# B, C and gate rows through repeated, packed copies in memory; stores from ScalarE; B products on GpSimd

## The diff under test

Four things are done together.

1. **Layout in memory.** For every chunk the B and C rows are written as `COPIES` = 4 copies, each copy n by n with the row of B and the row of C side by side (4 KB together), and 4 KB of padding behind each copy. The gates are written in `GCOPIES` = 2 copies, with the expert order changed on VectorE (the product `cc`) so that the two rows which a partition needs are neighbours.
2. **Loads.** A B row and a C row come together in one buffer, loaded by four transfers of 32 partitions and 4 KB to a partition, one from each copy. They are issued when both scan n-4 and addition n-4 are done. Gate rows come in four transfers of 32 partitions in place of two of 64.
3. **Stores.** ScalarE issues the stores, right behind the activations that make the data (slots 16 and 27 of the chunk before). SP only waits for them to have landed.
4. **Products with B.** GpSimd makes all 16 per chunk, in odd slots, for the step two ahead (`LEAD`); VectorE's scan waits for them.

```diff
+    COPIES = 4
+    GCOPIES = 1 if COPIES == 1 else 2
+    PAD = 1024
-    bc_dram = nc.dram_tensor("bc_dram", (2 * N, T), F32).ap()
-    gate_dram = nc.dram_tensor("gate_dram", (E, T), F32).ap()
-    gate_pairs = gate_dram.rearrange("(s h) t -> h s t", h=2)
+    bc_dram = nc.dram_tensor("bc_dram", (NCH, COPIES, N * 2 * CT + PAD), F32).ap()
+    gate_dram = nc.dram_tensor("gate_dram", (NCH, GCOPIES, E * CT + PAD), F32).ap()
...
+        bc_rows = sb("bc_rows", [P, BUFS, 2, CT])
+        b_rows, c_rows = bc_rows[:, :, 0, :], bc_rows[:, :, 1, :]
...
             def rows(c, n, first):
                 j = n % BUFS
                 if n == 0:
-                    sp.wait_ge(bc_ready, c + 1)
-                    sp.dma_start(bc_dram[:, sl(c)], bc_all[:, sl(c)]).then_inc(bc_stored, 16)
-                    sp.wait_ge(bc_stored, 16 * (c + 1))
+                    sp.wait_ge(bc_stored, 32 * (c + 1))
...
-                sp.dma_start(b_rows[:, j, :], bc_dram[n:n + 1, sl(c)].broadcast_to([P, CT])).then_inc(b_loaded[j], 16)
...
-                sp.dma_start(c_rows[:, j, :], bc_dram[N + n:N + n + 1, sl(c)].broadcast_to([P, CT])).then_inc(c_loaded[j], 16)
-
-            def gates_out(c):
...
+                for r in range(COPIES):
+                    part = slice(r * P // COPIES, (r + 1) * P // COPIES)
+                    sp.dma_start(bc_rows[part, j, :, :], bc_rows_of(c)[r:r + 1, n].broadcast_to([P // COPIES, 2, CT])
+                                 ).then_inc(b_loaded[j], 16)
             def gates_in(c, i):
...
+                if i == 0:
+                    sp.wait_ge(gate_stored, 16 * (c + 1))
                 wait(sp, gated_done, 2 * (k - SBUFS + 1))
                 for half in range(2):
+                    for r in range(GCOPIES):
+                        part = slice(half * I + r * I // GCOPIES, half * I + (r + 1) * I // GCOPIES)
+                        row = half * PAIRS + 2 * i
+                        sp.dma_start(gate_rows[part, j, :, :],
+                                     gate_rows_of(c)[r:r + 1, row:row + 2].broadcast_to([I // GCOPIES, 2, CT])
...
# GpSimd
+            def inject(c, n):
+                if n >= N:
+                    c, n = c + 1, n - N
+                if c < NCH and n in B_POOL:
+                    b = b_rows[:, n % BUFS, :]
+                    if n < LEAD:
+                        pool.wait_ge(dtx_ready, c + 1)
+                    pool.wait_ge(b_loaded[n % BUFS], 16 * COPIES * (c * (N // BUFS) + n // BUFS + 1))
+                    g.tensor_tensor(b, dtx_all[:, sl(c)], b, ALU.mult).then_inc(dbp_done, 1)
             def main(c, slot):
                 n = slot // 2 - 1
+                if slot % 2 == 1 and slot < 2 * N:
+                    inject(c, slot // 2 + LEAD)
...
# ScalarE, slot 16, behind bc_all; and slot 27, behind gate
+                    for w in range(2):
+                        act_e.dma_start(bc_rows_of(pc)[:, :, w, :].rearrange("r n t -> n r t"),
+                                        bc_all[w * N:(w + 1) * N, sl(pc)].unsqueeze(1).broadcast_to([N, COPIES, CT])
+                                        ).then_inc(bc_stored, 16)
...
+                    act_e.dma_start(gate_rows_of(pc).rearrange("r e t -> e r t"),
+                                    gate[:, :].unsqueeze(1).broadcast_to([E, GCOPIES, CT])).then_inc(gate_stored, 16)
```

More of the change, by code:

```diff
@@ L73, in layer_program, with bc_rows_of, gate_rows_of @@
     kept = nc.dram_tensor("rest_kept_dram", (P, T), F32).ap()
-    bc_dram = nc.dram_tensor("bc_dram", (2 * N, T), F32).ap()
-    gate_dram = nc.dram_tensor("gate_dram", (E, T), F32).ap()
-    gate_pairs = gate_dram.rearrange("(s h) t -> h s t", h=2)
+    bc_dram = nc.dram_tensor("bc_dram", (NCH, COPIES, N * 2 * CT + PAD), F32).ap()
+    gate_dram = nc.dram_tensor("gate_dram", (NCH, GCOPIES, E * CT + PAD), F32).ap()
+    def bc_rows_of(c):
+        return bc_dram[c][:, 0:N * 2 * CT].rearrange("r (n w t) -> r n w t", n=N, w=2)
+    def gate_rows_of(c):
+        return gate_dram[c][:, 0:E * CT].rearrange("r (e t) -> r e t", e=E)
     def col(v):
@@ L131, in layer_program @@
         gate_rows = sb("gate_rows", [P, SBUFS, 2, CT])
-        b_rows, c_rows = sb("b_rows", [P, BUFS, CT]), sb("c_rows", [P, BUFS, CT])
+        bc_rows = sb("bc_rows", [P, BUFS, 2, CT])
+        b_rows, c_rows = bc_rows[:, :, 0, :], bc_rows[:, :, 1, :]
         hsq = sb("hsq", [P, 2, CT], BF16)
@@ L198, in layer_program @@
             sem("up_done"), sem("gated_done"), sem("relu_done"), sem("sq_done"), sem("down_done"))
-        tanh_done, exp_done, db_done, scan_done = (
-            sem("tanh_done"), sem("exp_done"), sem("db_done"), sem("scan_done"))
+        tanh_done, exp_done, db_done, dbp_done, scan_done = (
+            sem("tanh_done"), sem("exp_done"), sem("db_done"), sem("dbp_done"), sem("scan_done"))
         ym_done, yacc_done, carry_done, hsq_done, norm_done = (
@@ L207, in layer_program @@
         b_loaded = [sem(f"b_loaded{j}") for j in range(BUFS)]
-        c_loaded = [sem(f"c_loaded{j}") for j in range(BUFS)]
         ot_ready, ot_done, res_ready, gmax_done = (
@@ L239, in par @@
             return bass.ds((c % 2) * CT, CT)
+        B_POOL = [n for n in range(N)]
+        LEAD = 2
         DVE_PREP = 21
@@ L316, in rows @@
                 if n == 0:
-                    sp.wait_ge(bc_ready, c + 1)
-                    alone(sp)
-                    sp.dma_start(bc_dram[:, sl(c)], bc_all[:, sl(c)]).then_inc(bc_stored, 16)
-                    sp.wait_ge(bc_stored, 16 * (c + 1))
+                    sp.wait_ge(bc_stored, 32 * (c + 1))
                     alone(sp)
@@ L342, in gates_in @@
                 j = k % SBUFS
+                if i == 0:
+                    sp.wait_ge(gate_stored, 16 * (c + 1))
+                    alone(sp)
                 wait(sp, gated_done, 2 * (k - SBUFS + 1))
                 for half in range(2):
-                    sp.dma_start(gate_rows[half * I:(half + 1) * I, j, :, :],
-                                 gate_pairs[half:half + 1, 2 * i:2 * i + 2, sl(c)].broadcast_to([I, 2, CT])
-                                 ).then_inc(g_loaded[j], 16)
+                    for r in range(GCOPIES):
[3 more added lines that the diff above has]
+                                     gate_rows_of(c)[r:r + 1, row:row + 2].broadcast_to([I // GCOPIES, 2, CT])
+                                     ).then_inc(g_loaded[j], 16)
             def transfers(c, first, last):
@@ L357, in transfers @@
                     if n == 1:
-                        gates_out(c)
                         gates_in(c, 0)
@@ L491, in _ @@
                 prep(0, slot)
+            for n in range(LEAD):
+                inject(0, n)
             chunk(0, True, False)
@@ L567, in prep @@
                     a.activation(bc_all[:, sl(pc)], M[0:2 * N, :], ACT.Copy).then_inc(bc_ready, 1)
+                    act_e.wait_ge(bc_ready, pc + 1)
+                    alone(act_e)
+                    for w in range(2):
+                        act_e.dma_start(bc_rows_of(pc)[:, :, w, :].rearrange("r n t -> n r t"),
+                                        bc_all[w * N:(w + 1) * N, sl(pc)].unsqueeze(1).broadcast_to([N, COPIES, CT])
+                                        ).then_inc(bc_stored, 16)
                 if slot == 17:
@@ L580, in prep @@
                     a.activation(gate[:, :], M[0:E, :], ACT.Copy).then_inc(gate_ready, 1)
+                    act_e.wait_ge(gate_ready, pc + 1)
+                    alone(act_e)
+                    act_e.dma_start(gate_rows_of(pc).rearrange("r e t -> e r t"),
+                                    gate[:, :].unsqueeze(1).broadcast_to([E, GCOPIES, CT])).then_inc(gate_stored, 16)
             def main(c, slot):
@@ L794, in prep @@
                     wait(dve, ct_done, pc)
-                    ch.then(v.tensor_tensor(cc[:, :, :], picked[:, :, :], root[:, :, :], ALU.mult))
+                    ch.then(v.tensor_tensor(cc[:, :, :].rearrange("p k (h s) -> p k s h", h=2),
+                                            picked[:, :, :].rearrange("p k (s h) -> p k s h", h=2),
+                                            root[:, :, :].rearrange("p k (s h) -> p k s h", h=2), ALU.mult))
                 if slot == 24.5:
@@ L806, in mul @@
                 if slot % 2 == 0:
-                    dve.wait_ge(g_loaded[k // 2 % SBUFS], 32 * (k // 2 // SBUFS + 1))
+                    dve.wait_ge(g_loaded[k // 2 % SBUFS], 32 * GCOPIES * (k // 2 // SBUFS + 1))
                 dve.wait_ge(up_done, c * SLOTS + slot + 1)
@@ L815, in ymul @@
                 dve.wait_ge(scan_done, c * N + n + 1)
-                dve.wait_ge(c_loaded[n % BUFS], 16 * (c * (N // BUFS) + n // BUFS + 1))
+                dve.wait_ge(b_loaded[n % BUFS], 16 * COPIES * (c * (N // BUFS) + n // BUFS + 1))
                 if n == 0:
@@ L850, in chunk @@
                         result(c - 1)
-                    if slot % 2 == 0 and n < N:
+                    if slot % 2 == 0 and n < N and n not in B_POOL:
```

(7 more changed lines are left out.)

## The program it belongs to

```python
# branch 1: a selective scan, state 128 x 16 for each of 2 sequences
dt = soft_clamp(softplus(xn @ Wdt.T + bdt), 0.001, 0.1, 0.5)
B, C = xn @ WB.T, xn @ WC.T                  # 16 values each per token
h = exp(soft_clamp(dt * A, -8, 8, 0.5)) * h + dt * B * xn   # step over 2048 tokens
h = h * min(20 / norm(h), 1)
y = h @ C + Dp * xn
# branch 2: 64 experts, 8 of them chosen per token, and one shared expert
routed = sum over e of combine[:, e] * (relu(xn @ up_w[e]) ** 2 @ down_w[e])
shared = relu(xn @ shared_up_w) ** 2 @ shared_down_w
```

## Where the time went without the edit

| | us |
|---|---|
| median of three runs | 801.61 |
| lowest, highest | 797.53, 803.5 |
| the profiled execution's own time | 801.14 |
| its span, first to last instruction | 799.3 |

### One profiled run, no edit

The page is one execution under the profiler, slowest core; times in us unless marked ns, Lnnn a source line. Parts: engine busy times, 40 slices in busy tenths (PEclk is TensorE's granted clock), DMA queues, the critical chain, the costliest instruction groups (busy, mean ns, idle before and its releaser), DMA issues.

```text
span 799.3 us, 8104 instructions
## 1 busy us (share of the span) xinstructions
PE 596.2 (75%) x1690; PEld 294.4 (37%) x1690; DVE 604.5 (76%) x1179; ACT 485.9 (61%) x939; POOL 298.8 (37%) x218
## 2 busy tenths in 40 slices
PE   3167778877697876867777867887769777696886
PEld 1133334433353433433333433433334333343443
DVE  4556697857977699766996769776797669965785
ACT  4544756648574776647665575755857477564564
POOL 2334244324444333432343324523444433342333
PEclk9979899988999989997999989999899999997999
DMA  9588976799768996789867997699976999678992
GB/s 213 107 163 169 222 206 152 169 167 266 191 140 171 214 242 178 157 165 231 225 169 145 171 264 199 149 174 170 256 207 148 152 218 244 174 138 169 259 262 59
DMA packets 102321, 149.34 MB, mean 187 GB/s; under 512 B 17952, under 2 KB 34944, under 8 KB 102272
## 3 DMA queue, kind: packets, MB, share of 16 engines
q1 hardware_dynamic: 101552, 148.66, 82.9%
q10 hardware_dynamic: 720, 0.17, 0.1%
HBM read 143.03 MB, written 5.77 MB: 186 GB/s over the span
## 4 chain that ended last, share of the span: by engine, by line
DMA 41%; DVE 18%; issue 14%; SPq 11%; ACT 9%; PE 6%; POOL 1%; DVEq 0%; POOLq 0%; ACTq 0%
DMA gate_rows<-gate_dram 32%; SPq L345 7%; DMA gate_dram<-gate 6%; DVE relu L810 5%; DMA bc_dram<-bc_all 2%; DVE c_rows L820 2%; PE DN L1003 2%; SPq L331 2%; SPq L325 1%; DVE masked L703 1%; ACT L553 1%; PE U L954 1%; DVE t2c L739 1%; POOL yacc L468 1%; ACT hsq L602 1%
## 5 line engine op out<-in xcount | busy, mean ns | idle before, releaser
L468 POOL TENSOR_TENSOR yacc<-yacc,c_rows 128x512 f32<-128x512 f32 x120 | 197.2, 1644 | 381.8 <-DVE c_rows L820 381.8
L616 ACT ACTIVATE act<-relu 128x512 f32<-128x512 f32 x256 | 160.9, 628 | 270.3 <-DVE relu L810 260.9
L1003 PE MATMUL DN<-act,down 128*128 128x512 f32 x512 | 282.4, 635 | 0.0
L810 DVE SCALAR_TENSOR_TENSOR relu<-U,gate_rows 128x512 f32<-128x512 f32 x256 | 173.7, 678 | 135.3 <-DMA gate_rows<-gate_dram 131.5
L954 PE MATMUL U<-x_hi,up_hi 128*128 128x512 f32 x256 | 144.2, 563 | 131.3 <-DVE relu L810 130.7
L954 PEld LDWEIGHTS U<-x_hi,up_hi 128*128 128x128 f32 x256 | 51.5, 201 | 247.8 <-DVE relu L810 224.8
L862 DVE TENSOR_TENSOR_SCAN DC<-DC,carry,b_rows 128x512 f32<-128x512 f32 x96 | 122.9, 1280 | 23.3 <-ACT DC L593 18.1
L1003 PEld LDWEIGHTS DN<-act,down 128*128 128x128 f32 x512 | 103.7, 203 | 25.5 <-issue 0.2
L955 PE MATMUL U<-x_lo,up_hi 128*128 128x512 f32 x256 | 108.5, 424 | 0.0
L956 PE MATMUL U<-x_hi,up_lo 128*128 128x512 f32 x256 | 107.7, 421 | 0.0
L854 DVE TENSOR_TENSOR b_rows<-dtx_all,b_rows 128x512 f32<-128x512 f32 x128 | 96.1, 751 | 0.0
(11 more groups left out here) (124 smaller groups left out, 533.0 us busy)
## 6 DMA issues: line engine op xcount, KB each, us to landing
gate_rows<-gate_dram SPq DMA_DIRECT2D x256, 256.0 KB, 9.2
b_rows<-bc_dram SPq DMA_DIRECT2D x128, 256.0 KB, 8.9
c_rows<-bc_dram SPq DMA_DIRECT2D x128, 256.0 KB, 8.9
xs<-in_L_attn_x SPq DMA_DIRECT2D x8, 256.0 KB, 5.8
down<-in_L_ffn_down_w SPq DMA_DIRECT2D x4, 512.0 KB, 7.3
xr<-in_L_attn_x SPq DMA_DIRECT2D x8, 256.0 KB, 6.0
rest_kept_dram<-rest SPq DMA_DIRECT2D x8, 256.0 KB, 8.6
out<-res SPq DMA_DIRECT2D x8, 256.0 KB, 7.4
```

Of the source, the lines that this page charges most:

```text
L468: g.tensor_tensor(yacc[:, :], yacc[:, :], c_rows[:, n % BUFS, :], ALU.add).then_inc(yacc_done, 1)
L616: a.activation(act_at(slot), relu[:, slot % 2, :], ACT.Square).then_inc(sq_done, 1)
L810: v.scalar_tensor_tensor(out=relu[:, slot % 2, :], in0=U[slot % 2][:, :], scalar=0.0, in1=gate_rows[:, k // 2 % SBUFS, slot % 2, :], op0=A ...
L1003: mm(DN[:, par(c)], w, act_at(slot), start=slot == 0, stop=slot == SLOTS - 1).then_inc(down_done, 1)
```

## A guess before measuring

The prediction took waits for DMA, chiefly gate rows, with slow loads in part of each chunk, as the bound. Start 38, seven periods 588 and last chunk 90 gave a 716 us span, with 1.8 us around it 718; range 650 to 808.

## On the chip

Change in run time: -12.5%.

| kernel | median us | profiled execution, span us | ratio to before, 95% interval |
|---|---|---|---|
| before | 802.56 (4 runs) | 801.14, 799.3 | 1 |
| after | 702.0 (699.56 to 702.85, 4 runs) | 699.56, 697.8 | 0.8753, 0.8708 to 0.8797 |

The change takes 12.5% off. 718 us was forecast, range 650 to 808. Now and then an execution of a kernel takes over 1.5% longer than that kernel's fastest; ratios leave such executions out, medians in the text do not.

What follows compares the result with a forecast made beforehand.

Steps and rivals of the forecast that it cites:

- The sum: Whole kernel: start 38 us, seven periods of 84 us making 588, last chunk 90, span 716, forecast 718 us.
- The slow rows: Loads of rows n < 8 in each chunk: 162 GB/s against 280 later, because of which table rows are read, not load.
- the copies and the packed rows: Table layout in memory: copies and packing should undo what makes some rows slow, supporting a 220 GB/s rate.
- The rate: DMA loads in every chunk: 18.0 MB at 220 GB/s gives 82 us per chunk; the ends give 111 and 64.
- Case A: DMA stops being the bound: rows at 280 GB/s or more, chunk 76 us, total time 654 us; chance 0.15.
- The loop: SP issues, landing, GpSimd product and addition: 10.3 us per two steps with a 6.4 us landing, 82.4 per chunk.
- The stores: Chunk boundary: stores on ScalarE take 75.8 us of waits out of SP's path, leaving VectorE 1.5 us idle per boundary.
- no wait of SP for a store except in chunk 0: SP's queue: expected sign that moving the stores worked, together with VectorE idling under 2 us at a boundary.
- The products on GpSimd: VectorE loses 12.0 us per chunk, GpSimd rises from 37 to about 52; held VectorE routing products cost some 3 us.
- Rival B: Loads in 32-partition slices: small transfers cap the rate at 190 GB/s, chunk 95 us, total time 806 us; chance 0.15.
- Rival C: Loop through SP and GpSimd: decides from landings of 7.9 us on, total time 880 or 944 us; chance 0.15.
- Rival D: SP's issuing: twice the issues at 0.7 us each take 93 us per chunk, total time 790 us; chance 0.05.

## Looking back

### Why the prediction was right, point by point

**The sum.** Each term was a little too long: a period 81.9 us against 84, the start 36.2 against 38, the last chunk 88.6 against 90. 7 x 2.1 + 1.8 + 1.4 = 18 us, which is all of the difference between 718 and the 699.6 of the profiled execution.

**The slow rows.** The step on which most rested, that rows n < 8 are slow by where they lie and not by load, is shown: changing only the pitch takes 10% off. The reason given for the change's success, "the copies and the packed rows", was right only in that the tables moved. Copies and slices were worth nothing that can be told, and packing nothing beyond the move itself. Of the signs named for this step, equal GB/s over the chunk came (220 and 221), half the packets did not (79156 against 102321).

**The rate.** I took 220 GB/s as the bound. The mean from 24 to 690 us came out at 220, but for another reason: full, the DMA engines move 247, at which the 18.0 MB of a chunk take 73 us of its 81.9; they are full for 0.86 of the time. Two errors cancelled: a rate set too low, and the engines' own stops priced at nearly nothing. So the step that took the rate as the bound of every chunk failed; it holds behind a boundary and in the last chunk. Case A was nearer in mechanism, yet not in time (654). That the sum came within 3% is in this part luck.

**The loop.** The second way to the same 82.4 us per chunk failed too. A landing was put at 6.4 us; the median of all slices is 3.3. With 1.7 us for four issues and 2.6 for a product and an addition, a round of two steps needs 7.6 us, where two steps take 10.2 (81.9 / 8).

**What bounds it instead.** In chunk 4 of the kernel after, three kinds of steps are seen. VectorE in order of time, the idle time in brackets:

```profile
382.44 1.23 DVE L897 TENSOR_TENSOR_SCAN DC<-DC,bc_rows 128x512 f32<-128x512 f32 x1 [0.71 <-ACT DC L623]
383.58 2.83 DVE L748 TENSOR_SCALAR xn<-xs,mv,rstd 128x128 f32<-128x128 f32 x4
...
389.98 1.22 DVE L897 TENSOR_TENSOR_SCAN DC<-DC,bc_rows 128x512 f32<-128x512 f32 x1
...
404.28 1.22 DVE L897 TENSOR_TENSOR_SCAN DC<-DC,bc_rows 128x512 f32<-128x512 f32 x1
...
413.69 1.23 DVE L897 TENSOR_TENSOR_SCAN DC<-DC,bc_rows 128x512 f32<-128x512 f32 x1 [5.61 <-ACT DC L623]
```

Here a step is the time from one scan to the next. From 389.98 to 404.28 four steps take 3.6 us each, TensorE's 3.62 for two slots. The step before takes 7.5, with the norm held up in it, and the one behind 9.4. In ScalarE's list at that place, two table loads and seven preparation activations, four of them ahead of the lines shown, stand before the second half of that scan's decay (L623):

```profile
407.90 0.67 ACT L620 ACTIVATE DC<-dt_all,a 128x512 f32<-128x512 f32 x1
408.51 0.62 ACT L646 ACTIVATE act<-relu 128x512 f32<-128x512 f32 x1
409.15 1.28 ACT L573 ACT_TABLE_LOAD   x1
410.44 0.63 ACT L573 ACTIVATE poly<-wexp 128x512 f32<-128x512 f32 x1
410.98 0.40 ACT L575 ACTIVATE root<-sig 128x256 f32<-128x256 f32 x1
411.40 1.28 ACT L577 ACT_TABLE_LOAD   x1
412.69 0.42 ACT L577 ACTIVATE root<-root 128x256 f32<-128x256 f32 x1
413.01 0.58 ACT L623 ACTIVATE DC<-DC 128x512 f32<-128x512 f32 x1
```

The same stop comes once in each of seven chunks, 5.5 to 5.6 us each and 39 us in sum. Five of the seven stand under "issue" in the waits above, but in all seven the same activation ends just before the scan starts. In chunk 3:

```profile
331.30 0.58 ACT L623 ACTIVATE DC<-DC 128x512 f32<-128x512 f32 x1
...
331.97 1.29 DVE L897 TENSOR_TENSOR_SCAN DC<-DC,carry,bc_rows 128x512 f32<-128x512 f32 x1 [5.48 <-issue]
```

Before, VectorE had these seven stops too, of 4.2 to 5.2 us and 32 us in sum (one stands under "issue" and is not in the earlier trace rows); no part of the change touches ScalarE's list there. The other 26 us of idling before the scan are short waits that hardly were there before. What taking work off ScalarE at that place would bring, no run tried.

**The stores.** Forecast to leave VectorE 1.5 us idle at a boundary; it is 2.1 at six of them and 3.5 at the last, now behind ScalarE. The sign "no wait of SP for a store except in chunk 0" did not come: SP waits for the gate store in every chunk, though only 0.7 to 1.9 us behind chunk 0. Alone they are worth 4%, with the new pitch 0.8%, not clear of nothing. The sum didn't separate these, so it didn't see the overlap.

**The products on GpSimd.** The additions took 1.29 us against 1.27 forecast (1.64 before). But of VectorE's 96 us only 53 were saved. Added up, its groups took 673.8 us before and take 607.2 now. Without the 96.1, those that both kernels have became 30 us longer, where I had allowed 3 per chunk, 24. The other 13 us were overlap: the groups add up to 69 us more than VectorE's busy time before and to 56 more after, so the products took less busy time than their own length. The instructions that grew lie beside GpSimd's. Two groups of the kernel after (busy us, mean ns of one):

```profile
L748 DVE TENSOR_SCALAR xn<-xs,mv,rstd 128x128 f32<-128x128 f32 x32 | 23.0, 777 | 4.0 <-POOL rstd L415 4.0
...
L733 DVE TENSOR_TENSOR masked<-sfc,g1c 128x256 f32<-128x256 f32 x8 | 10.9, 1366 | 0.3
```

They took 328 and 415 ns before. Of the eight places with four `xn`, seven lie beside GpSimd's instructions and take 2.7 to 4.1 us; the eighth, with GpSimd idle, takes 1.1, as all eight did before. The median of one is only 362 ns, the longest 2358. `masked` takes 1.50 us in the seven places beside GpSimd and 0.42 in the one without.

**Rival B** (small transfers cap the rate at 190): refuted. All B, C and gate loads are slices of 32 partitions, and with the engines full they run at 251 GB/s in the last chunk. The rule of the Trainium skill, page "SBUF — State Buffer", section "Door 1", under which the sum would have been about that of before, isn't borne out for several slices in flight together; a single such transfer wasn't measured. The prediction's remark that the trace of before has no transfer of 32 partitions holds for loads only: its B and C store reads 32.

**Rival C** (the loop): the mechanism exists, and one step less ahead brings 1.7%, of which a part may be VectorE's. B and C slices of 128 KB land in a median of 3.1 us in rows n < 8, where the loop's limit was put at 7.9. What it would do with slow loads wasn't seen.

**Rival D** (issue time): a group of four issues takes SP 1.70 us, 0.42 each against 0.35 assumed and the 0.7 of this rival. It was not the bound: SP still stands 131.9 us waiting for GpSimd's additions.

### What to carry to other kernels

When full DMA engines show two rates for the same kind of transfer, ask which addresses each stretch reads; padding two tables cost two numbers here and gave 10%, padding one gave four fifths of that, and it should be tried before copies, smaller pieces or new queues. When a product is moved ahead on an in-order engine, look at what stands behind it: it should be no earlier than its consumer needs, or it can put the wait for its own data in front of the work that releases the next load. Two gains that both shorten the wait for the same rows need not add up (here 4% and 10% gave 10.7%), so price the second with the first one in place. And an entry "issue" in a list of waits is not nothing: look what ended on the other engines when it ended.

### What was not expected of the hardware

- The rate of broadcast loads from two tables, 162 GB/s against 238, hangs on where the tables lie, and moving either of them brings about four fifths of the gain of moving both (ratios 0.9156 and 0.9227, both 0.9005).
- VectorE's `TENSOR_SCALAR` of `xn`, 128x128 out of `xs`, is held beside GpSimd's instructions as a `TENSOR_TENSOR` is: 777 ns on average against 328.
- Sixteen engines filling 128 partitions in slices of 32 reach 251 GB/s.
